# First attention of a two-attention block: another order for the row maxima, their turn and the copy of the sums

## The diff under test

Only the non-causal case (attention A) changes. The turn takes one more step: shift_parts (the split of the maxima) comes at COPY_AT - 1 = TURN_AT + 1, transpose and copy at TURN_AT + 2, and maxima of the group after next begin one step later, so three steps of a group hold no unit instead of two. The first differences of a group are computed right after the last unit of the group before, and their Relu is taken there too; the turned maxima use the even bank of the pair. VectorE copies `op` to `OS` in two halves in steps 2 and 4 of the next group, in place of one whole copy by ScalarE in step 4. In a unit the bias matmuls of both banks now come ahead of the row-tiled pair, so the bias opens the banks and the pair adds to them; both banks are signalled by the pair's matmuls.

```diff
@@ -870,7 +870,7 @@
         mp = ctx.enter_context(nc.psum_tensor(tag + "mp", [P, 2, BANK], F32))
         op = ctx.enter_context(nc.psum_tensor(tag + "op", [P, N], F32))
-        mtp = mp[:, 1, :].bitcast(BF16)
+        mtp = mp[:, 1 if causal else 0, :].bitcast(BF16)
@@ -897,7 +897,9 @@
         s_sh = [sem(f"shift_in{n}") for n in range(SETS)]
         OS_0 = 1
+        OUT_STEPS = 1 if causal else 2
         s_os = life.enter_context(nc.semaphore(tag + "out_copied"))
+        s_first_half = None if causal else sem("first_half_summed")
         O_0 = G * 16
         s_o = life.enter_context(nc.semaphore(tag + "out_stored"))
@@ -947,8 +949,9 @@
         max_done = [sum(max_width[:m]) / sum(max_width) for m in range(MU)]
         TURN_AT = max(i for i in range(len(steps)) if done[i] <= 1 - LEAD[causal])
-        behind = range(TURN_AT + 2, len(steps))
-        EARLY = sum(m < 1 - done[TURN_AT + 1] for m in max_done)
+        COPY_AT = TURN_AT + (1 if causal else 2)
+        behind = range(COPY_AT + 1, len(steps))
+        EARLY = sum(m < 1 - done[COPY_AT] for m in max_done)
         plan = [[] for _ in steps]
         for m in range(MU):
@@ -1033,7 +1036,7 @@
         def store_group(sp, b, hg):
-            sp.wait_ge(s_os, OS_0 + b * HG + hg + 1)
+            sp.wait_ge(s_os, OS_0 + OUT_STEPS * (b * HG + hg + 1))
             sp.dma_start(den[:], OS[D::VW, :].rearrange("g (c n) -> g c n", n=ROW)).then_inc(s_den, 16)
             for g in range(G):
@@ -1231,8 +1234,6 @@
                     act.wait_ge(s_o, O_0 + G * 16 * n)
                     act.wait_ge(s_den, DEN_0 + 16 * n)
-                    if n == 0 and not causal:
-                        act.wait_ge(s_select, 2)
                     act.activation(OS[:], op[:], ACT.Copy).then_inc(s_os, 1)
@@ -1241,17 +1242,15 @@
                 def odd_after(n, u):
-                    if u == 0:
-                        odd_above(n, 0)
                     if u + 1 < MU:
                         odd_above(n, u + 1)
+                    elif n + 1 < last:
+                        odd_above(n + 1, 0)
                 def turn(b, hg, final):
                     for i, (u, *_) in enumerate(steps):
                         maxima = [] if causal else planned(i, b, hg)
-                        if not causal and n > 0 and u == through[0]:
-                            copy_out(n - 1)
                         for m in maxima[:2]:
                             odd_after(m[0], m[3])
@@ -1267,10 +1266,11 @@
                         for m in maxima[2:]:
                             odd_after(m[0], m[3])
-                    if causal or final:
+                    if causal:
                         copy_out(n)
                 if not causal:
+                    odd_above(0, 0)
                     for u in range(MU):
                         odd_after(0, u)
@@ -1319,6 +1319,20 @@
                     vec.wait_ge(s_mt, n + 1)
                     vec.tensor_copy(mT[:], mtp[0:3 * G * NT, 0:P]).then_inc(s_mT, 1)
+
+                def copy_half(n, half):
+
+                    if half == 0:
+                        vec.wait_ge(s_first_half, n + 1)
+                    else:
+                        vec.wait_ge(s_pv, PV_0 + NT * (n + 1))
+                    vec.wait_ge(s_o, O_0 + G * 16 * n)
+                    vec.wait_ge(s_den, DEN_0 + 16 * n)
+                    if n == 0:
+                        vec.wait_ge(s_select, 2)
+                    cols = slice(half * BANK, (half + 1) * BANK)
+                    vec.tensor_copy(OS[:, cols], op[:, cols]).then_inc(s_os, 1)
+
                 if not causal:
@@ -1358,12 +1372,17 @@
                         invert(vec, n, i - SU // 2)
-                        if not final and i == TURN_AT:
+                        if not causal and n > 0 and i in (2, 4):
+                            copy_half(n - 1, i // 2 - 1)
+                        if not final and i == COPY_AT - 1:
                             shift_parts(n + 1)
-                        if not final and i == TURN_AT + 1:
+                        if not final and i == COPY_AT:
                             vec.wait_ge(s_sh[n % SETS], 48 * (n // SETS + 1))
                             copy_turned(n + 1)
+                    if final and not causal:
+                        copy_half(n, 0)
+                        copy_half(n, 1)
                 visit(vec, turn)
@@ -1411,16 +1430,15 @@
                     at = c0 - P * i + BEFORE
                     head = hg * G + g
-                    x = pe.matmul(bank[:, c0 // 2:c1 // 2], DGB[:, i, g, :], tabsb[:, head, at + odd:at + c1 - c0:2],
+                    pe.matmul(bank[:, c0 // 2:c1 // 2], DGB[:, i, g, :], tabsb[:, head, at + odd:at + c1 - c0:2],
+                              start=True, stop=True, skip_group_check=True)
+                    if c1 < N and not odd:
+                        pe.matmul(bank[:, c1 // 2:], DGB[:, i, g, :],
+                                  tabsb[:, head, NEAR:NEAR + 1].to_broadcast([P, (N - c1) // 2]),
                                   start=False, stop=True, skip_group_check=True)
-                    if c1 < N and not odd:
-                        x = pe.matmul(bank[:, c1 // 2:], DGB[:, i, g, :],
-                                      tabsb[:, head, NEAR:NEAR + 1].to_broadcast([P, (N - c1) // 2]),
-                                      start=False, stop=True, skip_group_check=True)
-                    return x
-
-
-                def differences(n, u):
+
+
+                def difference_bias(n, hg, u):
                     i, (g,), *_ = todo_m[u]
@@ -1429,35 +1447,49 @@
                     else:
                         pe.wait_ge(s_above, MU * n + u)
+                    bias(pair_banks(n, u)[1], i, g, hg, 1)
+
+
+                def differences(n, u):
+
+                    i, (g,), *_ = todo_m[u]
                     at = n % SETS
                     pe.matmul(pair_banks(n, u)[1], QA[at][EVEN_ROWS:K_ODD, g, i * P:(i + 1) * P],
-                              DA[at][EVEN_ROWS:K_ODD, g, :], start=True, stop=True, skip_group_check=True)
+                              DA[at][EVEN_ROWS:K_ODD, g, :], start=False, stop=True,
+                              skip_group_check=True).then_inc(s_diff, 1)
                     i, (g,), *_ = todo_m[u]
-                    if u == 0:
-                        if n < HG:
-                            pe.wait_ge(bf16_tables_in[hg], table_landed)
-                        if n > 0:
-                            pe.wait_ge(s_mT, n)
-                        differences(n, 0)
-                        bias(pair_banks(n, 0)[1], i, g, hg, 1).then_inc(s_diff, 1)
+                    if u == 0 and n > 0:
+                        pe.wait_ge(s_mT, n)
                     if n == 0:
                         wait_past(pe, s_max, MAX_0 + u - 3)
                     at = n % SETS
                     even = pair_banks(n, u)[0]
+                    bias(even, i, g, hg, 0)
+                    if u + 1 < MU:
+                        difference_bias(n, hg, u + 1)
                     pe.matmul(even, QA[at][0:EVEN_ROWS, g, i * P:(i + 1) * P], KA[at][0:EVEN_ROWS, g, 0::2],
-                              start=True, stop=True, skip_group_check=True)
+                              start=False, stop=True, skip_group_check=True).then_inc(s_max_mm, 1)
                     if u + 1 < MU:
                         differences(n, u + 1)
-                    bias(even, i, g, hg, 0).then_inc(s_max_mm, 1)
-                    if u + 1 < MU:
-                        i, (g,), *_ = todo_m[u + 1]
-                        bias(pair_banks(n, u + 1)[1], i, g, hg, 1).then_inc(s_diff, 1)
+                    elif 0 < n < last - 1:
+                        first_differences(n + 1, (hg + 1) % HG)
+
+
+                def first_differences(n, hg):
+
+                    if n < HG:
+                        pe.wait_ge(bf16_tables_in[hg], table_landed)
+                    if n > 0:
+                        early_one = 1 if n % SETS == 0 else 0
+                        pe.wait_ge(s_ld[n % SETS], 16 * loads * (n // SETS + 1 - early_one))
+                    difference_bias(n, hg, 0)
+                    differences(n, 0)
@@ -1489,11 +1521,15 @@
                 pe.wait_ge(early[2], 16 * early_loads)
+                if not causal:
+                    first_differences(0, 0)
                 for u in range(MU):
                     max_scores(0, 0, u)
                 pe.wait_ge(s_set, 16 * (SETS - 1) * (1 if causal else 2))
                 pe.wait_ge(s_ld[1], 16 * loads)
+                if not causal:
+                    first_differences(1, 1)
                 for u in range(EARLY):
                     max_scores(1, 1, u)
@@ -1505,8 +1541,10 @@
                         pe.wait_ge(s_exp, EXP_0 + SU * n + through[j])
                     begins = [P, BANK] if causal else [0, BANK]
-                    if j == 0 and lo == begins[0]:
+                    if j == 0 and causal and lo == begins[0]:
```

(4 more changed lines are left out.)

## What the kernel has to compute

```python
q, k, v = split_heads(h @ Wq.T + bq), split_heads(h @ Wk.T + bk), split_heads(h @ Wv.T + bv)   # 16 heads of 16
pos_bias = transpose(rel_embed[buckets(N, N)], (2, 0, 1))        # N = 1024
gates = sigmoid((split_heads(h) @ gru_W.T + gru_b).reshape(B, H, N, 2, 4).sum(-1))
gate_out = gates[..., 0:1] * (gates[..., 1:2] * gru_const - 1.0) + 2.0
scores = einsum('bhid,bhjd->bhij', q, k) / 4 + gate_out * pos_bias
out = einsum('bhij,bhjd->bhid', softmax(scores, axis=-1), v)
out = out.transpose(0, 2, 1, 3).reshape(B, N, E) @ Wo.T + bo
```

## Baseline

| | |
|---|---|
| time, median of 3 (lowest, highest) | 1139.52 us (1123.06, 1203.44) |
| profiled execution: time, span | 1118.49 us, 1116.8 us |
| spans of the cores | 1107.0 to 1116.8 us |
| PE, PEld busy | 84%, 34% |
| DVE, ACT, POOL busy | 68%, 57%, 38% |
| 210 to 310 us (in attention A): PE, DVE, ACT, POOL busy | 96.93, 72.87, 81.35, 63.84 us |
| the same: granted clock, mean busy share of the DMA engines | 0.98, 0.66 |

### One profiled run, no edit

One profiled execution on the slowest core, in us unless ns is written; L12 is line 12 of the kernel. 1 busy time (PEld: TensorE's weight loads), 2 busy tenths in 40 slices (PEclk: granted clock), 3 DMA queues, 4 the chain that ended last, 5 costly groups with the idle time before them and its releaser, 6 DMA issues. The chain is left out here.

```text
span 1116.8 us, 19791 instructions; the slowest of 8 cores (1107.0 to 1116.8 us)
## 1 busy us (share of the span) xinstructions
PE 932.6 (84%) x7340; PEld 380.4 (34%) x7340; DVE 756.7 (68%) x1659; ACT 636.4 (57%) x797; POOL 420.2 (38%) x456
## 2 busy tenths in 40 slices
PE   3894799999999999999988458686799999998842
PEld 2461233332333333332322344232344444442431
DVE  5645768686867667685744387637788888883186
ACT  1445578787878787887877113221366566666411
POOL 5336247574656566564556210111011111111310
PEclk9986789999999999998999766555699999998866
DMA  7698671483826462622050510144221133302231
GB/s 164 59 216 212 107 136 40 83 131 53 108 77 83 75 86 50 99 54 49 13 118 3 167 59 0 57 88 108 38 39 26 37 49 49 48 13 55 64 101 53
DMA packets 68021, 85.58 MB, mean 77 GB/s; under 512 B 21539, under 2 KB 40819, under 8 KB 67700
## 3 DMA queue, kind: packets, MB, share of 16 engines
q1 hardware_dynamic: 63684, 79.45, 38.0%
q10 hardware_dynamic: 3744, 4.59, 1.5%
q0 software_dynamic: 496, 0.26, 0.1%
HBM read 61.48 MB, written 21.77 MB: 75 GB/s over the span
## 5 line engine op out<-in xcount | busy, mean ns | idle before, releaser
L1207 POOL TENSOR_TENSOR Anear<-Agates,tabs 128x484 f32<-128x484 f32 (+2 forms) x256 | 241.0, 942 | 195.2 <-DVE Asc L1345 194.3
L1266 ACT ACTIVATE Aprob<-Asc 128x1024 f32<-128x1024 f32 x256 | 261.0, 1020 | 24.5 <-DVE Asc L1345 23.0
L1345 DVE TENSOR_TENSOR Asc<-Asc,Anear 128x484 f32<-128x484 f32 (+2 forms) x256 | 156.1, 610 | 117.0 <-PE Asc L1404 115.8
L1266 ACT ACTIVATE Cprob<-Csc 128x1024 f32<-128x1024 f32 (+4 forms) x176 | 149.7, 873 | 116.0 <-PE Csc L1396 115.6
L1293 DVE TENSOR_REDUCE Cmx<-Cmp 128x1 f32<-128x512 f32 (+3 forms) x276 | 176.1, 662 | 37.3 <-PE Cmp L1482 23.1
L1241 ACT ACTIVATE Aabove<-Amp 128x512 f32<-128x512 f32 x232 | 138.7, 598 | 93.3 <-PE Amp L1414 91.2
L1289 DVE CUSTOM_DVE_ANT_0 Aabove<-Amp,Aabove 128x512 f32<-128x512 f32 x232 | 159.5, 687 | 38.3 <-PE Amp L1417 37.0
L1513 PE MATMUL Aop<-Aprob,values 128*17 128x256 f32 x2048 | 162.3, 390 | 12.8 <-ACT Aprob L1266 6.6
L1181 POOL TENSOR_SCALAR_AFFINE_SELECT Cprob<-Cprob 128x512 f32<-128x512 f32 x64 | 40.8, 637 | 242.4 <-ACT Cprob L1266 242.4
L1414 PE MATMUL Amp<-tabsb,item 128*128 128x242 bf16 (+2 forms) x464 | 104.7, 269 | 0.0
L1404 PE MATMUL Asc<-AQA,AKA 99*128 99x512 bf16 (+9 forms) x440 | 99.3, 330 | 0.8 <-ACT Aprob L1266 0.7
(11 more groups left out here) (249 smaller groups left out, 1271.5 us busy)
## 6 DMA issues: line engine op xcount, KB each, us to landing
Agates<-gate SPq DMA_DIRECT2D x16, 1024.0 KB, 8.8
AQA<-q SPq DMA_DIRECT2D x35, 128.0 KB
o<-group_out SPq DMA_DIRECT2D x64, 64.0 KB, 2.1
item<-o SPq DMA_DIRECT2D x4, 1024.0 KB, 5.8
tabs<-skew SPq DMA_DIRECT2D x32, 121.0 KB, 8.0
AKA<-k SPq DMA_DIRECT2D x30, 128.0 KB
CQA<-q SPq DMA_DIRECT2D x30, 128.0 KB
q<-parts SPq DMA_DIRECT2D x4, 768.0 KB, 8.7
```

The source lines that it names most:

```text
L1207: pool.tensor_tensor(near[:, u % 2, 0:hi - lo], gates[:, g, lo:hi], tabs[:, hg * G + g, place], ALU.mult).then_inc(s_prod, 1)
L1266: act.activation(prob[:, j % 2, heads[0]:heads[-1] + 1, lo:], score_view(u, heads, lo), ACT.Exp).then_inc(s_exp, 1)
L1345: vec.tensor_tensor(sc[:, u % 2, lo:hi], sc[:, u % 2, lo:hi], near[:, u % 2, 0:hi - lo], ALU.add).then_inc(s_near, 1)
```

## Timing with the edit

New time over old: 0.9725, so faster.

The changed kernel took 1091.29 us (median of 5 runs, 1086.38 to 1165.2), the kernel before, run beside it, 1123.06 us (5 runs, 1118.94 to 1203.44). The ratio is 0.9725, 95% interval 0.9693 to 0.9757: 2.75% faster, 31 us of 1120. The highest times on both sides are runs in which one die was held at a lower clock; the ratios leave them out. The profiled execution took 1086.38 us, 32 us less than the one of before. In the mean of the eight cores its span is 30.6 us shorter: 3.3 us ahead of the first exponential of attention A, 21.6 in its first six groups, 2.9 in the last two, and 2.9 behind them, where the two kernels do the same. On the slowest core the last exponential of attention A ends at 614.8 us before and at 587.7 us after.

The account below looks back on a forecast made before the run. TensorE was taken to set the pace in attention A. Bias order (22 us plus some 3), copy (5) and turn (5) summed to 35 us off about 1120, 1085 us; it predicted 1086 us, range 1066 to 1112.

Parts of the forecast that it names:

- the new order of bias and pair: Attention A's steps on TensorE: bias ahead of the pair saves one tiling change, 22 us in seven groups plus some 3 ahead.
- the copy by halves: Sums of attention A copied by VectorE, holding up nothing, instead of 0.76 us of TensorE: 0.7 us a group, 5 in all.
- the turn: Between groups of attention A: VectorE's 1.61 us wait for the first unit shrinks, 5 us less in seven turns.
- The step of the forecast that failed: TensorE's steps with maxima: 0.11 us less for each of 29 units in seven groups, 22 us, plus some 3 ahead.
- computing the first differences early: At the turn: about 1 us goes of VectorE's 1.61 us wait for the first unit's differences, Relu and bias.
- The price of the third step: In each group: one more step with two units costs some 0.3 us, taken off the turn's gain of about 1 us.
- ScalarE's wait behind the split of the maxima: At the turn: ScalarE's 1.50 us wait for VectorE's near addition stays about as it is.
- The feared way to the other side: Attention A: VectorE's copies, odd-bank bias waiting for Relu, more two-unit steps cost TensorE 0.25 us a step: about 1150 us; slower, 0.04.

## Review

### Why the prediction was right in direction and size, and which terms missed

The forecast was 1086 us, a gain of 35 us: 25 from the new order of bias and pair, 5 from the copy by halves, 5 from the turn. The kernel became faster by 2.75% (ratio 0.9693 to 0.9757), 31 us of 1120. That the total fits is in part luck: the order gave 10 us less than forecast, the turn (split, transpose and copy of the maxima) gave nothing in a group at full clock, and the clock, which stood in no term, gave 5 us.

**The main cause: one change of the array's tiling fewer in each step.** TensorE sets the pace of attention A: it was busy 96.93 of 100 us in the middle of it before. A step went full array (scores), row-tiled (the pair that finds the row maxima), full array (its bias), column-tiled (sums); with the bias right behind the scores it has three changes instead of four. Starts of matmuls show it: scores to scores took 1.86 us before and 1.74 after, and 1.84 again when only the pair was put back first. The scores alone took 0.53 us ahead of the pair and 0.44 ahead of the bias. Put alone into the kernel before, this order gave a ratio of 0.9863 (0.9815 to 0.9911), 15 us or half of the gain; taken alone out of the change, the ratio went from 0.9725 to 0.9853. The Trainium skill, page "TensorEngine Tiling (Array Packing)", section "Key Properties", says that changing the tiling mode drains TensorE. The traces agree in so far as a change costs time, some 0.1 us for one change here.

**Its size was missed: 15 us, not 25.** The step of the forecast that failed took 0.11 us from each of 29 units in a group (the maxima of one head and 128 queries are a unit; a group has 32 of them, in 29 steps of the changed kernel), 22 us in all, and 3 us from the maxima computed ahead of the groups. With this part alone in the kernel before, a group is 1.93 us shorter, not 3.2, and ahead of the groups only 0.2 us are gained (43.1 us from the first maximum to the first exponential instead of 43.3, mean of the cores). Eighteen early steps gave 1.66 us (0.09 each), the other fourteen 0.27. In four of these, where VectorE also computes the inverses of the sums, the time even rose, from 6.89 to 7.03 us: the maximum came late and TensorE's bias waited for it. This row is from the timeline of the whole change:

```profile
352.87 0.11 PEld L1433 LDWEIGHTS Amp<-tabsb,item 128*128 128x128 bf16 x2 [0.45 <-DVE Amx L1289]
```

The last step of a group, with two units, rose from 3.13 to 3.32 us. In such a step the banks of the first unit have to be read before anything of the second is written, so the order of the second's matmuls is in the chain, and in the new order the even bank is complete only behind the bias matmuls of both banks and the pair. With the pair first, in the whole change otherwise, the step with two units in the middle of a group took 2.90 us instead of 3.13. A step whose length another engine is about to set does not give back all that is taken from the first engine.

**The copy was right, and a little more than forecast.** It was said to free 0.7 us a group, 5 us in all. With the copy put back whole on ScalarE a group took 58.78 us instead of 57.81: 0.97 us, and 5.8 us over all groups in the mean of the cores. By time this run alone does not show it (ratio 0.9826, 0.9733 to 0.9919); the traces do. VectorE makes the two copies of 0.69 us (0.6 forecast) in time that it had free: the steps that hold them take 1.75 us, as their neighbours do.

**The turn missed: its 5 us in the groups did not come.** The forecast gave 1 us a group for computing the first differences early, less 0.3 us for the third step without a unit. The first of these terms was right in a turn of two steps, where early differences made a group 0.99 us shorter (57.80 to 56.81); beside the third step they are worth 0.53 us. The price of the third step was wrong: it made a group 1.00 us longer (56.81 to 57.81), not 0.3. It moves a unit into a step that then has two, and that step takes 3.13 us instead of 1.70, a cost of 1.43 us, less 0.4 saved at the turn. With both parts of the turn undone a group at full clock took 57.80 us, so the two parts are worth nothing together there. The forecast also left ScalarE's wait behind the split of the maxima at 1.50 us; it fell to 0.90 us. What the third step gave was not forecast: one unit fewer is computed ahead of the groups, and the time from the first maximum to the first exponential falls by 2.1 us (42.4 to 40.3). By time the kernel with both parts undone (ratio 0.9758, 0.9713 to 0.9803) can't be told from the whole change.

**The clock gave 5 us, and the forecast left it out.** Before, the granted clock fell behind three of the first six turns on the slowest core, and those groups took 62.15, 62.16 and 63.60 us instead of 60.71: 5.8 us in all. Over the eight cores it fell behind 19 of 48 turns, and groups two to six took 5.2 us more for it in the mean. In the trace of before TensorE was busy 1.91 of 3 us at such a turn and ran at 0.55 in the next 3 us; at the same turn after it was busy 2.35 of 3 us, and the clock stayed at 1.00. The Trainium skill, page "TensorE: Matmul & The Clock Gate", section "Part 1: The HAM clock gate", says that the clock is halved after idleness and comes back with activity. The rows agree in part: the clock was 1.00 ahead of the turn and 0.55 behind it, but TensorE had been idle for only a third of the time. The new order alone left the falls (22 of 48). With the copy by halves added to it they came 6 times, on three cores; with the turn of the change added in place of the copy they did not come, and with either part of that turn beside the copy neither. So the copy and the turn each take away most or all of the falls, and these 5 us belong to neither alone. No run has the kernel before with one of them and without the new order, so what either does there is not shown.

**The sum.** This is an account from the traces, in the mean of the eight cores, whose spans fell by 30.6 us: 13.6 for the order in seven groups at full clock, 5.8 for the copy, 5.2 for the falls of the clock, 3.0 ahead of the groups (43.3 to 40.3), together 27.6. The pieces were not all measured one by one. Another 2.9 us lie behind attention A, where nothing was changed; spans of the cores of one run differ by 10 us.

**The feared way to the other side** was that the new order would make TensorE wait for the Relu ahead of the pair, and that steps with two units would cost more. The latter came: it took a good part of the gain, but at 1.0 us a group it stayed smaller than the 1.93 us of the order.

### What to carry to other kernels

Where a step mixes full-array, row-tiled and column-tiled matmuls, count the changes of tiling and put accumulations of the same tiling next to each other, even if another matmul then opens the bank. Before multiplying a gain by the number of steps, look in each kind of step for the engine that is next to set the pace, and for steps that handle two units through one buffer: these cost far more than one unit's work. A pause that looks cheap may cost twice: look at the granted clock behind it, and on every core, as the falls differ between the cores of one run. Undo each part of a change by itself: here the third step without a unit cost 1.0 us a group and could have been left out.

### What the runs showed of the hardware

- The same matmuls took 1.84 us in one order and 1.74 us in another. In the profile this time is hidden in "busy": PE's busy time fell by 37 us with the number of matmuls unchanged at 7340. The 37 us hold the changes of tiling and the time at 1.2 GHz.
- At a turn where TensorE was busy 1.91 of 3 us the granted clock fell to 0.55 for the next 3 us; at the same turn of the changed kernel it was busy 2.35 of 3 us and the clock did not fall. In the kernel with the order and the copy of the change and the turn of before, the clock fell behind 6 of 48 turns that all have the same instructions. What decides this was not tried.
